# Traced delays and durations in the planner of a four-layer transformer kernel

## What was changed

Every edit is to a number that only the planner reads. Delays from one engine's end to the start of what waits for it: TensorE 0.12 to 0.27 us, with 0.32 for scores; ScalarE 0.27 to 0.145, with 0.264 for exponentials; VectorE 0.08 to 0.145; GpSimd 0.1 to 0.15. Seventeen durations are set anew, among them the P·V product, the evacuations, the normalisation, the shift of the exponent `neg`, and layer b's jobs; the extra time for a switch from scores to other products goes from 0.096 to 0.097. Priorities, buffers and the instructions issued are the same; their order is what `run` makes of the numbers. The diff, with the unchanged lines left out:

```diff
--- before.py
+++ after.py
...
-C_SWITCH = 0.096
+C_SWITCH = 0.097
...
-C_PV = 0.245
-LAT = {"DMA": 0.0, "PE": 0.12, "ACT": 0.27, "DVE": 0.08, "POOL": 0.1, "SP": 0.05}
+C_PV = 0.248
+LAT = {"DMA": 0.0, "PE": 0.27, "ACT": 0.145, "DVE": 0.145, "POOL": 0.15, "SP": 0.05}
+LAT_E, LAT_S = 0.264, 0.32
...
-                            exp_end[ks[0][1]] = now + d + LAT["ACT"]
+                            exp_end[ks[0][1]] = now + d + LAT_E
...
-                                events.append((now + d + LAT[e], seq, "done", k))
+                                lat = LAT_S if k[0] == "S" else LAT_E if k[0] == "E" else LAT[e]
+                                events.append((now + d + lat, seq, "done", k))
...
-                job(("mk", i), "POOL", 1.2, -2000, [("E", i)])
+                job(("mk", i), "POOL", 1.15, -2000, [("E", i)])
...
-                job(("ue", u), "DVE", 0.72, -2000,
+                job(("ue", u), "DVE", 0.77, -2000,
...
-        job(("ln1", L, t), "DVE", 1.7, prio - (1500 if L == "x" and t < 4 else 0.02), pre + two)
+        job(("ln1", L, t), "DVE", 1.6, prio - (1500 if L == "x" and t < 4 else 0.02), pre + two)
...
-        job(("rs", L, t), "POOL", 1.2 if wa else 0.85, prio - 1000, [("ln1", L, t)])
-        job(("ln2", L, t), "ACT" if wa else "DVE", 1.2 if L in FFN else 0.95, prio - (1500 if wa else 0.03),
+        job(("rs", L, t), "POOL", 1.4 if wa else 0.93, prio - 1000, [("ln1", L, t)])
+        job(("ln2", L, t), "ACT" if wa else "DVE", 1.24 if wa else 0.81, prio - (1500 if wa else 0.03),
...
-        group(("T", L, t), ND, prio, [("ln2", L, t)], e, 1.02 if e == "ACT" else 0.7, each=0.055, step=8)
+        group(("T", L, t), ND, prio, [("ln2", L, t)], e, 1.01 if e == "ACT" else 0.68, each=0.055, step=8)
...
-            job(("sa", L, x, p, s), "POOL", 1.1, prio, ks)
+            job(("sa", L, x, p, s), "POOL", 1.15, prio, ks)
...
-        job(("neg", L, p, s), "POOL", 1.35, -1500, pre)
+        job(("neg", L, p, s), "POOL", 1.72 if (s if L == "a" else s == 0) else 1.27, -1500, pre)
...
-                      xT(L, cc) + [("w" + x.lower(), L, p, s)], "DVE", 0.7,
+                      xT(L, cc) + [("w" + x.lower(), L, p, s)], "DVE", 0.69,
...
-                  [ev("T", "x", t)] + wv_of(L, q, dict(vparts(L, t))[q]), where(key), 0.6 if where(key) == "ACT" else 0.72,
+                  [ev("T", "x", t)] + wv_of(L, q, dict(vparts(L, t))[q]), where(key), 0.38 if where(key) == "ACT" else 0.69,
...
-                    group(("O", L, t, j), ND, d + 0.01 * j, c[:1] + list(w) + got, "DVE", 0.7)
+                    group(("O", L, t, j), ND, d + 0.01 * j, c[:1] + list(w) + got, "DVE", 0.69)
...
-                group(("O", L, t, j), ND, d + 0.01 * j, c + list(w) + got, "DVE", 0.7, hold=last)
+                group(("O", L, t, j), ND, d + 0.01 * j, c + list(w) + got, "DVE", 0.69, hold=last)
...
-            group(("XV", L, c), ND, B - 1 + 0.01 * c, xT(L, c) + [("vd", L)], "ACT", 0.8)
+            group(("XV", L, c), ND, B - 1 + 0.01 * c, xT(L, c) + [("vd", L)], "ACT", 0.59)
...
-                      xT(L, cc) + [ev("E" + x, L, p, i) for i in range(2)], "DVE", 0.7, epre=ep)
+                      xT(L, cc) + [ev("E" + x, L, p, i) for i in range(2)], "DVE", 0.75, epre=ep)
...
-            group(("bq", "b", c, d), ND, b0 + 0.1 * d + 0.05, xT("b", c) + [("bw", "q"), att_end], "DVE", 0.8,
+            group(("bq", "b", c, d), ND, b0 + 0.1 * d + 0.05, xT("b", c) + [("bw", "q"), att_end], "DVE", 0.78,
...
-            job(("ysq", c, d), "ACT", 0.7, b0, [ev("bq", "b", c, d)] + ([("bs", "b", c - 1, 1)] if c else []))
-            group(("bg", "b", c, d), ND, b0 + 3 + 0.1 * d, xT("b", c) + [("bw", "g")], "ACT", 0.75,
+            job(("ysq", c, d), "ACT", 0.63, b0, [ev("bq", "b", c, d)] + ([("bs", "b", c - 1, 1)] if c else []))
+            group(("bg", "b", c, d), ND, b0 + 3 + 0.1 * d, xT("b", c) + [("bw", "g")], "ACT", 0.6,
...
-            job(("ba1", c, d), "DVE", 0.75, bd + 0.1 * d,
+            job(("ba1", c, d), "DVE", 0.69, bd + 0.1 * d,
...
-            job(("bw1", c, d), "ACT", 0.64, b0 + 0.1 * d, [("ba2", c, d)])
+            job(("bw1", c, d), "ACT", 0.81, b0 + 0.1 * d, [("ba2", c, d)])
...
-        group(("bs", "b", c, 0), ND, b0 + 0.9, [ev("bq", "b", c, d) for d in range(ND)], "DVE", 0.5,
+        group(("bs", "b", c, 0), ND, b0 + 0.9, [ev("bq", "b", c, d) for d in range(ND)], "DVE", 0.69,
...
-        group(("bs", "b", c, 1), ND, b0 + 0.95, [("ysq", c, d) for d in range(ND)], "DVE", 0.5,
+        group(("bs", "b", c, 1), ND, b0 + 0.95, [("ysq", c, d) for d in range(ND)], "DVE", 0.69,
...
```

## What the kernel has to compute

```python
x = x + attn_a(layernorm(x))   # causal softmax attention, 16 heads of 64, Q K V O projections
x = x + ffn(layernorm(x))
x = x + attn_b(layernorm(x))   # y = q * scan(v): state = lam*state + v per head;
                               # y = layernorm(y) * silu(x @ Wg.T); y @ Wo.T
x = x + ffn(layernorm(x))

def ffn(h):
    # gate: softmax over the top 2 of 8 experts, from the mean over tokens
    # svd_moe(h, P) = h @ Wm.T + sum_k gate_k * ((h @ V_k.T) * S_k) @ U_k.T + b
    q, k, v = svd_moe(h, q) * SCALE, svd_moe(h, k), svd_moe(h, v)   # 16 heads of 64
    ctx = softmax(q @ k.T) @ v          # full attention, no mask
    return svd_moe(ctx, o)
```

## Baseline

| what | us |
|---|---|
| time, median of 2 | 1940.63 (1940.5 to 1940.77) |
| profiled execution, its time | 1939.14 |
| profiled execution, span of the slowest core (of all: 1926.5 to 1937.6) | 1937.6 |
| TensorE products, busy | 1831.7 (95%) |
| ScalarE, busy | 1465.5 (76%) |
| VectorE, busy | 873.2 (45%) |
| GpSimd, busy | 645.8 (33%) |

### Its profile

The page is one execution under the profiler, slowest core; times in us unless marked ns, Lnnn a source line. Parts: engine busy times, 40 slices in busy tenths (PEclk is TensorE's granted clock), DMA queues, the critical chain, the costliest instruction groups (busy, mean ns, idle before and its releaser), DMA issues.

```text
span 1937.6 us, 55461 instructions; the slowest of 8 cores (1926.5 to 1937.6 us)
## 1 busy us (share of the span) xinstructions
PE 1831.7 (95%) x21055; PEld 1009.0 (52%) x21055; DVE 873.2 (45%) x1612; ACT 1465.5 (76%) x1482; POOL 645.8 (33%) x850
## 2 busy tenths in 40 slices
PE   7999999998999999899899999999999999899998
PEld 3444554454455555555566444444455555555554
DVE  4566444674443223333344768876433223332221
ACT  3655777786069999999999243343099999999997
POOL 4777656222153202333432212133253012334221
PEclk8999999999999999999999999999999999999999
DMA  6455343553121003251233704436101011112242
GB/s 133 61 120 116 56 78 45 145 173 106 38 60 43 21 10 75 60 112 41 97 110 117 156 1 136 126 101 182 55 20 43 21 32 43 43 35 71 97 140 95
DMA packets 101873, 155.75 MB, mean 80 GB/s; under 512 B 55792, under 2 KB 62960, under 8 KB 101360
## 3 DMA queue, kind: packets, MB, share of 16 engines
q1 hardware_dynamic: 79056, 119.60, 19.5%
q0 software_dynamic: 20544, 31.46, 10.7%
q10 hardware_dynamic: 2016, 1.15, 0.3%
HBM read 138.55 MB, written 33.55 MB: 89 GB/s over the span
## 4 chain that ended last, share of the span: by engine, by line
PE 74%; ACT 12%; issue 7%; POOL 3%; DVE 2%; ACTq 1%; DVEq 0%; DMA 0%; POOLq 0%; SPq 0%
PE psd L1227 15%; PE psx L1255 13%; ACT MISC L1310 12%; PE psx L1168 9%; PE psd L1191 7%; PE psd L1187 5%; PE psd L1168 5%; PE psx L1187 5%; PE psx L1161 4%; PE psd L1161 4%; PE psx L1191 1%; PE psd L1195 1%; PE psx L1171 1%; POOL MISC L1736 1%; PE psd L1145 1%
## 5 line engine op out<-in xcount | busy, mean ns | idle before, releaser
L1310 ACT ACTIVATE MISC<-psd,NEGC 128x1024 bf16<-128x1024 f32 x1312 | 1343.3, 1122 | 222.2 <-PE psd L1227 182.8
L1255 PEld LDWEIGHTS psx<-VT,MISC 128*128 128x128 bf16 x10368 | 391.5, 97 | 182.9 <-issue 132.3
L1255 PE MATMUL psx<-VT,MISC 128*128 128x65 bf16 x10368 | 467.8, 194 | 10.3 <-DVE MISC L1522 3.5
L1227 PE MATMUL psd<-XA,KT 64*128 64x256 bf16 x4096 | 313.8, 272 | 39.1 <-ACT MISC L1310 35.6
L1227 PEld LDWEIGHTS psd<-XA,KT 64*128 64x128 bf16 x4096 | 165.3, 94 | 176.6 <-issue 158.9
L1168 PE MATMUL psx<-XB,MISC 128*128 128x512 bf16 x848 | 227.5, 380 | 7.9 <-DVE KMX L1451 4.9
L1699 POOL TENSOR_TENSOR MISC<-KT 128x512 bf16<-128x512 bf16 x96 | 100.3, 1044 | 247.3 <-DVE KT L1432 199.8
L1699 POOL TENSOR_TENSOR MISC<-XA 128x512 bf16<-128x512 bf16 x64 | 66.8, 1044 | 264.5 <-DVE XA L1445 198.9
L1742 POOL TENSOR_TENSOR XB<-XB 128x1024 f32<-128x1024 f32 x32 | 75.1, 2351 | 141.4 <-DMA XB<-Xs 141.4
L1187 PE MATMUL psx<-W,XA 128*128 128x512 bf16 x440 | 116.8, 383 | 1.5 <-issue 0.8
L1168 PEld LDWEIGHTS psx<-XB,MISC 128*128 128x128 bf16 x848 | 72.1, 97 | 82.8 <-issue 30.8
(11 more groups left out here) (196 smaller groups left out, 2126.5 us busy)
## 6 DMA issues: line engine op xcount, KB each, us to landing
Xs<-XA SPq DMA_DIRECT2D x32, 512.0 KB, 4.4
XB<-Xs SPq DMA_DIRECT2D x32, 512.0 KB, 3.7
XA<-xin SPq DMA_DIRECT2D x16, 512.0 KB, 4.7
MISC<-fWk SPq DMA_DIRECT2D x16, 512.0 KB, 3.7
MISC<-fWq SPq DMA_DIRECT2D x16, 512.0 KB, 3.4
MISC<-fWo SPq DMA_DIRECT2D x16, 512.0 KB, 3.5
Xs<-XB SPq DMA_DIRECT2D x16, 512.0 KB, 3.1
XA<-Xs SPq DMA_DIRECT2D x16, 512.0 KB, 4.5
```

The source lines that it names most:

```text
L1227: ins = mm(pd[:, h * 512 + kb * 256 + q0:h * 512 + kb * 256 + 256], ks[64 * h:64 * h + 64, :], q[64 * h:64 * h + 64, q0:], start=True, sto ...
L1255: ins = mm(o[:, g0:g0 + 65], w, vhead(2 * c["m"] + kb, 2 * p + h), start=c["first"] and kb == 0 and qb == 0 and h == 0, stop=c["last"] and ...
L1310: s_.activation(RING[i % NRING], PSD[P.slot[i]][:], AF.Exp, bias=NEGC[:, nc_:nc_ + 1], scale=ASCALE if L == "a" else 1.0).then_inc(aX, 1)
```

## Expected

The prediction took ScalarE to bound the two full attentions and TensorE to set the pace elsewhere. An eighth of 48 us of idle time would come back: 1940.6 - 6 = 1934.6 us, given as 1935 us, range 1922 to 1949.

## Measured

Slower: a run takes 1.1% more time than it did.

The changed kernel took 1962.92 us (median of 11) beside 1940.63 us before (median of 10): a ratio of 1.0106, 95% interval 1.0089 to 1.0123. It is about 20.6 us slower, within 2% and outside the forecast range. The ratios here leave out the disturbed, slow executions, which the medians still hold. The profiled execution took 1964.04 us, the span of its slowest core is 1962.5 us.

What follows compares the result with a forecast made beforehand.

Steps and rivals of the forecast that it cites:

- forecast range: Whole kernel: 1922 to 1949 us around an expected 1935 us, with chance 0.96 of staying within 2%.
- 11 us of idle to win: Both full attentions: ScalarE idles only 11.2 us in 980 us, the most that any order could return there.
- the steady attention keeps its order in the main: Steady attention: order mostly unchanged, as a score slot's planned turn, 0.80 us after 0.61, stays under ScalarE's 1.02 us per instruction.
- TensorE's idle time of 64 us there: Both full attentions: TensorE idles 63.7 us although ScalarE is busy almost throughout.
- the 48 us of idle time: Idle time open to a better order: at most 37 us outside the full attentions and 11 us inside; an eighth returns.
- the way to the other side: Full attentions or stage borders: a late projection or shift starves ScalarE, plus 10 us to 1951 us; over 2% slower 0.02.
- the shift wait of 36.2 us: ScalarE's waits for the exponent's shift, 36.2 us, said to lie mostly where the other engine binds or in the first attention.

## Looking back

### Why the prediction was wrong

The main cause of the outcome: in each of the two full attentions ScalarE runs out of work before the last pair of heads, because that pair's K and Q projections, and with them the shift of its exponent, come late. It waits 18.9 us for shifts in the first (on the slowest core 16.7 of them at the last pair) and 14.2 in the second (medians of the eight cores), where the kernel before waits 0. The two attentions became 13.8 and 8.7 us longer, and the kernel 20.6 us slower (ratio 1.0106, interval 1.0089 to 1.0123).

What puts the projections late is the turn of a PSUM bank as the planner counts it: end of the products, evacuation on VectorE, bank free. The change raised it from 0.12 + 0.70 + 0.08 = 0.90 us to 0.27 + 0.75 + 0.145 = 1.17 for K and Q in these layers, and to 1.12 for the groups whose evacuation stays at 0.70. Only one bank is left to such groups during a full attention. The planner never holds TensorE back for a group that is almost ready: it passes it over for a P·V product and the next scores. Scores for two tiles come every 2 us, and a group of one to four products then misses its place between them by a few tenths of a microsecond. The short groups started 1.3 to 1.4 us apart in a stretch of the old order and 1.5 to 2.5 in the new one, 350 products of K and Q were done from 560 to 900 us before and 320 after, and the debt falls due at the last pair. With the old bank turn alone put back into the changed kernel 344 products were done in that stretch, both holes were gone and the ratio was 1.0025 (1.0006 to 1.0043); with the new bank turn alone put into the old kernel it was 320, the holes were 17.9 and 12.6 us and the ratio 1.0087 (1.0068 to 1.0106). In both runs the turn was edited by the planned delays of all TensorE work but scores and of all VectorE work.

Point by point:

- *That the change moves only the order, and that the two full attentions are bound by ScalarE with 11 us of idle to win.* Right. But the bound was used for the gain alone. A stage in which one engine is 99% busy has next to nothing to win and no bound on what it can lose.
- *That the steady attention keeps its order in the main, since a turn of a score slot is planned as 0.80 us and 0.61, both under the 1.02 us of an exponential.* This is the step that failed. The arithmetic holds for the slots of scores; the same arithmetic was not done for the other ring that the corrected delays go round, the one free bank. Its planned turn went from 0.90 to 1.17 us, and by 900 us the order was 30 products of K and Q behind. TensorE's idle time of 64 us there looked like slack, and was not slack for these groups: they wait for their bank, not for TensorE. (The 1.02 us is the spacing of ScalarE's instructions; its busy time for one is 1.01.)
- *That an eighth of the 48 us of idle time comes back, 6 us.* It did not: the term came out as a loss of 20.6 us. A gain of that kind did appear: outside the holes ScalarE was busy 180.00 of the 180 us from 560 to 740, where it had been busy 178.66, and holes of 33.1 us lengthened the attentions by only 22.5. It comes with the bank turn: 178.13 us with the old turn put back into the changed kernel, 180.00 with the new turn alone in the old one. When the Q projections of the last pair's second half were given a later priority in the changed kernel, holes 13.6 us shorter bought 8.4 us of attention. The better-fed ScalarE goes with fewer projections between its scores; that the gain is for this reason paid back at the end fits the figures and was not tested apart.
- *That priorities set for the old delays might bring a projection or a shift late and let ScalarE run dry, plus 10 us.* This is what happened. It was named as the way to the other side, with the full attentions among the places, given little weight, and priced at half of the 20.6 us.
- *That the shift wait of 36.2 us lies mostly where another engine binds, or in the first attention.* True of the kernel before, where none of it lies in a full attention. Of the 70.8 us after, 32.2 on the slowest core do.
- *Within 2%, between 1922 and 1949 us.* The time stayed within 2%, and outside this range.

Not all of the loss divides into parts. The new delays of scores, exponentials and other ScalarE work alone, in the old kernel, cost as much as the whole change (1.0102, interval 1.0078 to 1.0127) with no hole at all, 14 us of it in the causal layer, which the full change left 2 us shorter than before. All new delays without the new durations cost 1.0206. The new durations alone cost 1.0081, with holes of 13.5 and 3.0 us. Their planned bank turn for K and Q is 0.95 us, the same as in the changed kernel with the old turn put back, which has no hole: whether a group finds its place depends on the other planned times too, and the length of the turn by itself forecasts no hole.

Shown, then: the whole loss of this change lies in the two full attentions (22.5 us by the medians of the cores), putting the two old delays of the bank turn back takes both holes and three quarters of the loss away, and the two new ones alone make both holes in the old kernel (they are not the only edits that can: the durations alone make smaller ones). Not shown: what a hole costs for its length (the run with shorter holes was some 4 us faster, inside the noise), and why the causal layer loses with the score delays alone. Adding the new durations took that loss away, and so did adding the new bank turn; both times GpSimd's new delay of 0.15 us came with it, so which part does it is open.

The corrected numbers themselves agree with the trace. In the stretches looked at, VectorE started 0.09 to 0.17 us after the recorded end of a group's last product, and TensorE 0.14 to 0.25 us after VectorE's end. The planner ends a product after 0.2165 us where the record has 0.38, so its 0.27 us stand for about 0.11 us from the recorded end. The Trainium skill, page "Perfetto Trace Analysis", section "Tensor Engine Instruction (MATMUL, LD_WEIGHTS)", says that a matmul's reported end is an estimate and that the semaphore becomes visible to other engines only after PSUM has acknowledged; the gaps of 0.09 to 0.17 us fit that order of events. In a stretch at 773 us of the kernel before, the old, too short delays acted as a permission: they let TensorE stand up to 0.77 us for a bank rather than lose a place in a grid of 2 us. The corrected delays took that permission away, and nothing in the planner's rule replaced it.

### What to carry to other kernels

When the numbers of a greedy planner are corrected, work out the new time of every ring that they go round, the smallest first (here one bank), and compare it with the grid that the work is fitted into. A greedy rule that never waits can turn a few tenths of a microsecond into a whole period. And look at what the plan itself foresees before anything is run: in all seven reordered kernels its holes in the full attentions were right to within 3 us. It was no guide to the causal layer: from the old plan to the new one the first full attention moved 17 us later, and on the chip it started 2 us earlier.

### What the runs showed of the hardware

TensorE becomes slower inside a hole. Windows around the first hole of the kernel after, which lasts from 927.4 to 944.15 us (the granted clock is the third number from the end):

```profile
900.00:920.00 20.00, 18.28 (x271) 11.36 (x271) 5.54 (x10) 20.00 (x21) 5.21 (x7) 1.00 0.19 58
920.00:940.00 20.00, 14.38 (x155) 7.34 (x149) 6.63 (x12) 7.42 (x8) 6.46 (x6) 1.00 0.15 46
940.00:960.00 20.00, 13.36 (x169) 8.13 (x170) 3.50 (x7) 15.22 (x16) 13.59 (x13) 0.74 0.36 98
```

```profile
936.00:940.00 4.00, 1.40 (x5) 0.29 (x3) 1.91 (x3) 0.00 (x0) 2.19 (x2) 1.00 0.53 186
940.80:950.00 9.20, 5.61 (x54) 3.20 (x54) 2.08 (x3) 5.85 (x6) 8.35 (x8) 0.50 0.64 171
```

From 940.8 to 950 us the granted clock was 0.50 of full, the lower of the two levels, 1.2 GHz, and eight score products took 1.04 us there and 0.61 elsewhere. Before the fall TensorE worked in pieces between evacuations: it was busy 14.38 of the 20 us from 920 to 940 and 1.40 of the last 4. The Trainium skill, page "TensorE: Matmul & The Clock Gate", section "Part 1: The HAM clock gate", says that this clock follows how busy TensorE has been recently, and that the idle state is 1.2 GHz. The rows agree. No long pause came before this fall: the longest idle time of TensorE between the hole's start and the fall was 1.12 us. The mean clock of the slowest core was 0.985 after and 0.992 before. ScalarE worked without a pause from the hole's end to 959 us, so I put little of the loss down to the clock; no run tested it.
